# Down stage of an AdaLN block: raw blocks landing in their high and low places, loads further ahead, masks loaded first

## The chip, the cores and the metric

One Trainium2 chip, one core. The metric is device time in microseconds of one launch; before the change it is 1778.89 us, the median of three runs (1774.51 to 1784.38).

## The reference

```python
x = L0_attn_data                                  # (4, 512, 1024) f32
mod = (silu(c) @ wmod).reshape(4, 6, 1, -1)       # sa, ca, ga, sb, cb, gb
# ga, gb: sign kept, magnitude at least 0.25
h = layernorm(x) * (1 + ca) + sa
x = x + ga * (h @ (weight * block_mask).T)        # mask in blocks of 32 x 32
h = layernorm(x) * (1 + cb) + sb
w1, w2, w3 = dequant_nf4(...)                     # hidden size 2752
x = x + gb * ((silu(h @ w1.T) * (h @ w2.T)) @ w3.T)
```

## The kernel before

Every f32 product is made of three matmuls of high and low parts (high x high, high x low, low x high). The attention stage runs over 16 tiles of 128 tokens, after the modulation rows, the block masks and the masked weight are made. The up stage runs over 21 chunks of 128 hidden units and a tail of 64, four blocks of 512 tokens each, and stores h and the decoded w3 in DRAM. The down stage is a Strassen-like scheme of seven block products ("m6", "m2", ...), each of eight tiles of 11 x 3 matmuls. For each tile a block sum S of h, and for each product a block sum T of w3 in 11 chunks, is read from DRAM; VectorE adds two raw blocks where the sum has two, ScalarE copies the high part, VectorE subtracts to get the low part. Raw blocks of T pass through two buffers, raw blocks of S through two pairs, high and low parts of S through two more. The next product's T chunks are made during the eight tiles of the current one, by the list UNITS; SyncE issues every load in program order, each raw load after the low part that frees its buffer.

Of the kernel before, what the change touches and what calls it, by code (L numbers as in the profile page):

```python
# [51 lines left out]
UNITS = [(0, 1), (2,), (3, 4), (5, 6), (7, 8), (9,), (10,), ()]  # L52
# [13 lines left out]
def adaln_kernel(nc, cT, x, w12q, w12s, w3q, w3s, wT, maskT, wmod, out):  # L66
# [36 lines left out]
    def x_slot(t):  # L103
# [12 lines left out]
    chunk_kb = [[128, 132, 156] + [4 * i for i in range(4)] + [64 + 4 * i for i in range(4)],  # L116
                [16 + 4 * i for i in range(HC)]]
    TH = [[at(f"t_hi_{i}_{k}", [HALF], F32R, kb) for k, kb in enumerate(chunk_kb[i])] for i in range(2)]
    TL = [[at(f"t_lo_{i}_{k}", [HALF], F32R, kb + 2) for k, kb in enumerate(chunk_kb[i])] for i in range(2)]
    TR = [at(f"t_raw_{i}", [2, HALF], F32, 182 + 4 * i) for i in range(2)]  # L120
    SR = [[at(f"s_raw_{i}_{k}", [HC, P], F32, kb + 5.5 * k) for k in range(2)] for i, kb in enumerate((171, 140))]
    SH = [at(f"s_hi_{i}", [HC, P], F32R, kb) for i, kb in enumerate((160, 190))]
    SL = [at(f"s_lo_{i}", [HC, P], F32R, kb + 5.5) for i, kb in enumerate((160, 190))]
# [3 lines left out]
    X2 = [at(f"x2_{i}", [HALF], F32, kb) for i, kb in enumerate((60, 62, 201))]  # L127
# [52 lines left out]
    s_raw_loaded = [sem(f"s_raw_loaded_{i}") for i in range(2)]  # L180
    t_raw_loaded = [sem(f"t_raw_loaded_{i}") for i in range(2)]
    x2_loaded = [sem(f"x2_loaded_{i}") for i in range(3)]
# [95 lines left out]
    def s_loads(m):  # L278
        return 16 * sum(len(PRODUCTS[n // JT][1]) for n in range(m % 2, m + 1, 2))
# [8 lines left out]
    def t_loads(g):  # L288
        return 16 * sum(1 if one_row(n // HC) else len(PRODUCTS[n // HC][3]) for n in range(g % 2, g + 1, 2))
# [28 lines left out]
    with block:  # L318

        @block.sync  # L320
        def _(sp):
# [42 lines left out]
            load_x(1)  # L364
            for j in range(3):
                load_wmod(j)
            for j in range(2):
                load_mask(j)
            load_wmod(3)
            for j in range(2):  # L370
                load_weight(j)
            for j in range(2, 4):
                load_mask(j)
            for j in range(2, 4):
                load_weight(j)
# [4 lines left out]
            for j in range(4, 7):  # L380
                load_wmod(j)
# [91 lines left out]
            def load_s(m):  # L473
                p = m % 2
                if m >= 2:
                    sp.wait_ge(s_lo, m - 1)
                for n, (r, half) in enumerate(PRODUCTS[m // JT][1]):
                    tile = (half - 1) * TILES + (r - 1) * JT + m % JT
                    sp.dma_start(SR[p][n][:].rearrange("p c k -> p (c k)"),
                                 h_d[tile * P:(tile + 1) * P, :]).then_inc(s_raw_loaded[p], 16)  # L480

            def load_t(g):
                q, i, k = g % 2, g // HC, g % HC
                if g >= 2:
                    sp.wait_ge(t_lo, g - 1)
                blocks = PRODUCTS[i][3]
                if one_row(i):
                    row = ((blocks[0][0] - 1) * HC + k) * P
                    sp.dma_start(TR[q][:].rearrange("p a n -> p (a n)"), w3_d[row:row + P, :]).then_inc(t_raw_loaded[q], 16)
                else:  # L490
                    for n, (half, d) in enumerate(blocks):
                        row = ((half - 1) * HC + k) * P
                        sp.dma_start(TR[q][:, n, :], w3_d[row:row + P, (d - 1) * HALF:d * HALF]).then_inc(t_raw_loaded[q], 16)

            def up_io(c, cpar):
# [16 lines left out]
                if c == FULL - 1:  # L512
                    store_w3(c, 3, par[3])
                store_h(c, 3)
# [13 lines left out]
            load_t(0)  # L528
            load_t(1)
            sp.wait_ge(w3_stored, 16 * CH)  # L530
            for k in range(2):
                sp.wait_ge(h_stored[k], 16 * FULL * TPB // 2)
            load_s(0)
            load_t(2)
            load_t(3)
            load_s(1)
            for b in range(TPB):
                store_h(FULL, b)
                for g in {0: (4, 5, 6), 1: (7, 8), 2: (9, 10), 3: ()}[b]:
                    load_t(g)  # L540

            sp.wait_ge(stage_done, 1 + CH)
            sp.wait_ge(h_made, TPB * (CH + 1))
# [3 lines left out]
            def load_x2(f):  # L547
                _, r, d, j = FINALS[f]
                if f >= 3:
                    sp.wait_ge(out_made, f - 2)  # L550
                row = ((r - 1) * JT + j) * P
                sp.dma_start(X2[f % 3][:], x2_d[row:row + P, (d - 1) * HALF:d * HALF]).then_inc(x2_loaded[f % 3], 16)
# [16 lines left out]

            def down_io(m):  # L570
                i, j = m // JT, m % JT
                if m + 2 < MTILES:
                    load_s(m + 2)
                if i + 1 < len(PRODUCTS):
                    for k in UNITS[j]:
                        load_t((i + 1) * HC + k)
                if m >= 1:
                    for f in finals_of(m - 1):
                        store_out(f)
                        if f + 3 < len(FINALS):  # L580
                            load_x2(f + 3)
                        if f == 2 * JT - 1:
                            load_gates(1)

            load_gates(2)
            for f in range(3):
                load_x2(f)
            for m in range(MTILES):
                down_io(m)
            for f in finals_of(MTILES - 1):  # L590
                store_out(f)
# [30 lines left out]
        def _(act):  # L622
# [96 lines left out]
            copy_rows(0)  # L719
            copy_rows(1)  # L720
            act.wait_ge(mod_read, 2)
            input1(0)
            weight_high(0)
            weight_high(1)
# [89 lines left out]
            def s_high(m):  # L814
                p = m % 2
# [4 lines left out]
                if m >= 2:  # L820
                    act.wait_ge(m_done, m - 1)
                act.activation(SH[p][:], SR[p][0][:], ACT.Copy).then_inc(s_hi, 1)  # L822

            def t_high(i, k):
                g = i * HC + k
                if TWO_T[i]:
                    act.wait_ge(t_added, t_adds(i, k))
                else:
                    act.wait_ge(t_raw_loaded[g % 2], t_loads(g))
                if i >= 2:  # L830
                    act.wait_ge(m_done, JT * (i - 1))
                act.activation(TH[i % 2][k][:], TR[g % 2][:, 0, :], ACT.Copy).then_inc(t_hi, 1)  # L832
# [11 lines left out]
            act.wait_ge(stage_done, 1 + FULL)  # L844
            for k in range(3):
                t_high(0, k)
            act.wait_ge(w3_stored, 16 * CH)
            s_high(0)
            silu(FULL, 0, TAIL)
            for k in range(3, 6):  # L850
                t_high(0, k)
            silu(FULL, 1, TAIL)
            for k in range(6, 9):
                t_high(0, k)
            silu(FULL, 2, TAIL)
            for k in range(9, HC):
                t_high(0, k)
            silu(FULL, 3, TAIL)
            act.wait_ge(h_made, TPB * (CH + 1))
            for k in range(2):  # L860
                act.wait_ge(h_stored[k], 16 * CH * TPB // 2)
            for m in range(MTILES):
                i, j = m // JT, m % JT
                if m + 1 < MTILES:
                    s_high(m + 1)
                if m >= 1:
                    copy_product(m - 1)
                if i + 1 < len(PRODUCTS):
                    for k in UNITS[j]:
                        t_high(i + 1, k)  # L870

        @block.vector
        def _(dve):
# [189 lines left out]
            read_mod(0)  # L1063
            read_mod(1)
            mask_weight(1)
            split_weight(0)
            split_weight(1)
            low_part1(0)
            sum_mask(2)
            low_part1(1)  # L1070
            sum_mask(3)
            mask_column(1)
            block_mask(1)
            mask_weight(3)
            split_weight(2)
            split_weight(3)

            for t in range(TILES):
                if t == 0:
                    ln1_sums(2)  # L1080
                    ln1_factors(2)
                    set_aside(0)
                    gate(0)
# [85 lines left out]
            def s_add(m):  # L1169
                p = m % 2  # L1170
                if TWO_S[m // JT]:
                    dve.wait_ge(s_raw_loaded[p], s_loads(m))
                    op = ALU.add if PRODUCTS[m // JT][2] > 0 else ALU.subtract
                    dve.tensor_tensor(SR[p][0][:], SR[p][0][:], SR[p][1][:], op).then_inc(s_added, 1)  # L1174

            def s_low(m):
                p = m % 2
                dve.wait_ge(s_hi, m + 1)
                dve.tensor_tensor(SL[p][:], SR[p][0][:], SH[p][:].bitcast(F32), ALU.subtract).then_inc(s_lo, 1)  # L1179

            def t_add(i, k):
                g = i * HC + k
                if TWO_T[i]:
                    dve.wait_ge(t_raw_loaded[g % 2], t_loads(g))
                    op = ALU.add if PRODUCTS[i][4] > 0 else ALU.subtract
                    dve.tensor_tensor(TR[g % 2][:, 0, :], TR[g % 2][:, 0, :], TR[g % 2][:, 1, :], op).then_inc(t_added, 1)  # L1186

            def t_low(i, k):
                g = i * HC + k
                dve.wait_ge(t_hi, g + 1)  # L1190
                dve.tensor_tensor(TL[i % 2][k][:], TR[g % 2][:, 0, :], TH[i % 2][k][:].bitcast(F32), ALU.subtract).then_inc(t_lo, 1)
# [10 lines left out]
            def finish(f, c, m, step, op=ALU.add):  # L1202
# [5 lines left out]
                dve.wait_ge(x2_loaded[f % 3], 16 * (f // 3 + 1))  # L1208
                dve.wait_ge(c_step, step + 2)
                fin = dve.tensor_tensor(c[:, j, :], c[:, j, :], X2[f % 3][:], ALU.add)  # L1210
# [35 lines left out]
            dve.wait_ge(stage_done, 1 + FULL)  # L1246
            t_units(0, range(3))
            s_add(0)
            s_low(0)
            make_h(FULL, 0)  # L1250
            t_units(0, range(3, 6))
            make_h(FULL, 1)
            t_units(0, range(6, 9))
            make_h(FULL, 2)
            t_units(0, range(9, HC))
            t_low(0, HC - 1)
            s_add(1)
            make_h(FULL, 3)
            for m in range(MTILES):
                i, j = m // JT, m % JT  # L1260
                if m + 1 < MTILES:
# [251 lines left out]
```

## Time and profile before

| | before |
|---|---|
| median of three runs | 1778.89 us |
| profiled execution, own time | 1777.36 us |
| span of its profile | 1775.6 us |
| granted TensorE clock, mean | 0.962 |
| PE matmul busy | 1635.7 us (92%) |
| VectorE busy | 725.1 us (41%) |
| ScalarE busy | 931.7 us (52%) |
| DMA, mean | 151 GB/s |

PE is TensorE, PEld its weight loads, DVE VectorE, ACT ScalarE, SPq the queue of SyncE. L1467 to L1469 are the matmuls of the down stage, L1424 to L1426 those of the up stage, L1179 is the low part of S. The clock is a fraction of full speed. A granted clock below one makes a matmul longer, and the PE is then counted as busy for longer.

### The profile page before, as it was taken

What the parts mean: (1) busy time and instruction counts of PE and PEld (TensorE: products, weight loads), DVE (VectorE), ACT (ScalarE), POOL (GpSimd) and SP (SyncE); (2) the same over time, 40 slices, a digit from 0 to 9 for tenths busy, and PEclk for the clock granted to TensorE, in tenths of its full rate; (3) what the DMA queues carried; (4) which work ended last, traced back from release to release, by engine and by line L of the source; (5) the groups of instructions that cost most, each with busy time, mean ns of one, the idle gap of its engine ahead of it and who ended that gap; (6) DMA issues with size and microseconds to landing.
All of it is one profiled execution on the core that took longest, in us unless ns stands there. A gap on an engine that the chain in (4) does not pass through costs nothing.

```text
span 1775.6 us, 18715 instructions
## 1 busy us (share of the span) xinstructions
PE 1635.7 (92%) x7468; PEld 1334.8 (75%) x7468; DVE 725.1 (41%) x1015; ACT 931.7 (52%) x1136; POOL 9.1 (1%) x11
## 2 busy tenths in 40 slices
PE   4879999999999999999999999999199888798997
PEld 1657788888888888888888888887178776686786
DVE  3777787421221211111111122222355556566577
ACT  2345576986666666666666666663133222232320
POOL 1000000000000000000000000000000000000000
PEclk7889999999999999999999999999599999898999
DMA  9765223342232333322222223225376557666766
GB/s 374 278 238 183 105 102 112 89 123 87 86 89 91 93 91 91 92 87 86 86 87 86 87 87 92 92 63 173 128 287 251 198 178 273 211 203 213 280 224 227
DMA packets 126887, 267.30 MB, mean 151 GB/s; under 512 B 9928, under 2 KB 60488, under 8 KB 126800
## 3 DMA queue, kind: packets, MB, share of 16 engines
q1 hardware_dynamic: 126800, 266.10, 44.5%
q8 instruction: 59, 0.97, 0.2%
q14 instruction: 28, 0.23, 0.0%
HBM read 210.45 MB, written 55.61 MB: 150 GB/s over the span
## 4 chain that ended last, share of the span: by engine, by line
PE 69%; DVE 11%; DMA 10%; ACT 5%; issue 4%; SPq 1%; DVEq 0%; ACTq 0%
PE ps L1425 17%; PE ps L1424 17%; PE ps L1426 17%; DMA t_raw<-w_d 7%; PE ps L1467 3%; PE ps L1468 3%; PE ps L1469 3%; ACT s_hi L822 2%; PE ps L1348 2%; PE ps L1349 2%; PE ps L1350 2%; DVE s_raw L1174 2%; PE ps L1310 2%; DMA wmod<-wmod 1%; DVE t_raw L1186 1%
## 5 line engine op out<-in xcount | busy, mean ns | idle before, releaser
L1424 PE MATMUL ps<-ffn_in_hi,w_hi 128*128 128x512 f32 x1344 | 523.8, 390 | 0.0
L1426 PE MATMUL ps<-ffn_in_hi,w_lo 128*128 128x512 f32 x1344 | 523.0, 389 | 0.0
L1425 PE MATMUL ps<-ffn_in_lo,w_hi 128*128 128x512 f32 x1344 | 522.9, 389 | 0.0
L633 ACT ACTIVATE decoded<-decoded 128x1024 f32<-128x1024 f32 (+1 forms) x441 | 467.8, 1061 | 14.0
L1467 PE MATMUL ps<-t_hi,s_hi 128*128 128x512 f32 x616 | 250.3, 406 | 84.6 <-DVE s_lo L1179 45.5
L1424 PEld LDWEIGHTS ps<-ffn_in_hi,w_hi 128*128 128x128 f32 x1344 | 252.3, 188 | 52.5 <-DVE h_tile L1129 0.3
L1426 PEld LDWEIGHTS ps<-ffn_in_hi,w_lo 128*128 128x128 f32 x1344 | 252.2, 188 | 52.5
L1425 PEld LDWEIGHTS ps<-ffn_in_lo,w_hi 128*128 128x128 f32 x1344 | 252.3, 188 | 52.0
L882 DVE SCALAR_TENSOR_TENSOR decoded<-decoded,w_scale 128x1024 f32<-128x1024 f32 (+1 forms) x63 | 77.3, 1226 | 504.3 <-ACT decoded L633 504.3
L1468 PE MATMUL ps<-t_lo,s_hi 128*128 128x512 f32 x616 | 246.9, 401 | 0.0
L1469 PE MATMUL ps<-t_hi,s_lo 128*128 128x512 f32 x616 | 246.4, 400 | 0.0
L1467 PEld LDWEIGHTS ps<-t_hi,s_hi 128*128 128x128 f32 x616 | 120.3, 195 | 117.9 <-DVE s_lo L1179 53.5
L832 ACT ACTIVATE t_hi<-t_raw 128x512 fp32r<-128x512 f32 x77 | 48.6, 632 | 270.8 <-DVE t_raw L1186 209.3
L765 ACT ACTIVATE silu_g<-ps 128x512 f32<-128x512 f32 (+1 forms) x88 | 52.4, 596 | 253.2 <-PE ps L1426 250.9
L822 ACT ACTIVATE s_hi<-s_raw 128x1408 fp32r<-128x1408 f32 x56 | 77.1, 1376 | 127.1 <-DVE s_raw L1174 77.2
L1129 DVE TENSOR_TENSOR h_tile<-silu_g,ps 128x512 f32<-128x512 f32 x84 | 57.6, 686 | 210.8 <-ACT silu_g L765 210.8
L1469 PEld LDWEIGHTS ps<-t_hi,s_lo 128*128 128x128 f32 x616 | 120.0, 195 | 26.1
L1468 PEld LDWEIGHTS ps<-t_lo,s_hi 128*128 128x128 f32 x616 | 120.5, 196 | 25.0
L1179 DVE TENSOR_TENSOR s_lo<-s_raw,s_hi 128x1408 fp32r<-128x1408 f32 x56 | 91.0, 1626 | 110.2 <-ACT s_hi L822 110.2
L1348 PE MATMUL ps<-attn_w_hi,attn_in_hi 128*128 128x512 f32 x256 | 104.0, 406 | 3.7 <-DVE attn_w_lo L1053 3.4
L668 ACT ACTIVATE modulated<-ps,mod 128x128 f32<-128x128 f32 x224 | 81.6, 466 | 40.1 <-PE ps L1310 36.1
L1349 PE MATMUL ps<-attn_w_lo,attn_in_hi 128*128 128x512 f32 x256 | 102.3, 400 | 0.0
(101 smaller groups left out, 1204.0 us busy)
## 6 DMA issues: line engine op xcount, KB each, us to landing
s_raw<-h_d SPq DMA_DIRECT2D x96, 704.0 KB, 5.8
wmod<-wmod SPq DMA_DIRECT2D x12, 2048.0 KB, 11.2
h_d<-h_tile SPq DMA_DIRECT2D x88, 256.0 KB, 2.6
t_raw<-w_d SPq DMA_DIRECT2D x88, 256.0 KB, 4.0
codes<-w12q SPq DMA_DIRECT2D x41, 512.0 KB, 3.7
w_d<-decoded SPq DMA_DIRECT2D x22, 512.0 KB, 4.0
t_raw<-w_d SPq DMA_DIRECT2D x22, 512.0 KB, 3.9
w_scale<-w3s SPq DMA_DIRECT2D x43, 256.0 KB, 5.3
```

Of the source, the lines that this page charges most:

```text
L633: act.activation(ACC[npar][0:rows, :], src[0:rows, :], ACT.Prelu, bias=bias, scale=sign, alpha=slope).then_inc(line_ready, 1)
L668: ins = act.activation(dst[:, c, :], ps[:, src + c // 4, (c % 4) * P:(c % 4 + 1) * P], ACT.Identity, bias=mods[:, b, c:c + 1], scale=mods[ ...
L822: act.activation(SH[p][:], SR[p][0][:], ACT.Copy).then_inc(s_hi, 1)
L1179: dve.tensor_tensor(SL[p][:], SR[p][0][:], SH[p][:].bitcast(F32), ALU.subtract).then_inc(s_lo, 1)
L1348: pe.matmul(acc, AH[par][:, c, :], WH[:, c, cols], start=(c == 0), stop=False)
L1349: pe.matmul(acc, AH[par][:, c, :], WL[:, c, cols], start=False, stop=False)
L1424: pe.matmul(acc, RH[ring][:, k, :], HH[:, b, k, :], start=(k == 0), stop=False)
L1425: pe.matmul(acc, RH[ring][:, k, :], HL[:, b, k, :], start=False, stop=False)
L1426: last = pe.matmul(acc, RL[ring][:, k, :], HH[:, b, k, :], start=False, stop=(k == C - 1))
L1467: pe.matmul(acc, SH[p][:, k, :], TH[i % 2][k][:], start=(k == 0), stop=False)
L1468: pe.matmul(acc, SH[p][:, k, :], TL[i % 2][k][:], start=False, stop=False)
L1469: last = pe.matmul(acc, SL[p][:, k, :], TH[i % 2][k][:], start=False, stop=(k == HC - 1))
```

## The change

T raw blocks now land at the address of the high and low parts of their chunk (both blocks in 4 KB, high over the one, low over the other), and S raw blocks at the address of the high and low parts of one of four slots. T chunks are loaded two at a time, one unit for each of the first six tiles of the product before; S is loaded three tiles ahead. The first S is loaded before the last store of the up stage; T chunks of the first product and the second S are loaded during the tail. High and low parts of S are made two tiles ahead, T units one tile after their load. The first eight tiles wait each for their own part of the tail of h instead of for all of it. Residual rows have six buffers instead of three. In the front all four mask pieces are loaded ahead of the modulation weights, wmod pieces 4 and 5 ahead of the wait for the second block mask, and the orders on VectorE, ScalarE and TensorE follow.

```diff
-UNITS = [(0, 1), (2,), (3, 4), (5, 6), (7, 8), (9,), (10,), ()]
+UNITS = [(0, 1), (2, 3), (4, 5), (6, 7), (8, 9), (10,)]
...
-    chunk_kb = [[128, 132, 156] + [4 * i for i in range(4)] + [64 + 4 * i for i in range(4)],
-                [16 + 4 * i for i in range(HC)]]
+    chunk_kb = [[128, 132, 140, 144, 148, 156, 0, 4, 8, 12, 64], [16 + 4 * i for i in range(HC)]]
...
-    TR = [at(f"t_raw_{i}", [2, HALF], F32, 182 + 4 * i) for i in range(2)]
-    SR = [[at(f"s_raw_{i}_{k}", [HC, P], F32, kb + 5.5 * k) for k in range(2)] for i, kb in enumerate((171, 140))]
-    SH = [at(f"s_hi_{i}", [HC, P], F32R, kb) for i, kb in enumerate((160, 190))]
-    SL = [at(f"s_lo_{i}", [HC, P], F32R, kb + 5.5) for i, kb in enumerate((160, 190))]
+    TR = [[at(f"t_raw_{i}_{k}", [2, HALF], F32, kb) for k, kb in enumerate(chunk_kb[i])] for i in range(2)]
+    slot_kb = (176, 160, 187, 68)
+    SH = [at(f"s_hi_{i}", [HC, P], F32R, kb) for i, kb in enumerate(slot_kb)]
+    SL = [at(f"s_lo_{i}", [HC, P], F32R, kb + 5.5) for i, kb in enumerate(slot_kb)]
+    SR = [at(f"s_raw_{i}", [2, HC, P], F32, kb) for i, kb in enumerate(slot_kb)]
...
-    X2 = [at(f"x2_{i}", [HALF], F32, kb) for i, kb in enumerate((60, 62, 201))]
+    X2 = [at(f"x2_{i}", [HALF], F32, kb) for i, kb in enumerate((171, 173, 60, 62, 199, 201))]
...
# SyncE, front
+            for j in range(4):
+                load_mask(j)
             for j in range(3):
                 load_wmod(j)
-            for j in range(2):
-                load_mask(j)
+            load_weight(0)
             load_wmod(3)
-            for j in range(2):
+            for j in range(1, 4):
                 load_weight(j)
-            for j in range(2, 4):
-                load_mask(j)
-            for j in range(2, 4):
-                load_weight(j)
+            load_wmod(4)
+            load_wmod(5)
             sp.wait_ge(mask_step, MASK_STEPS + 2)
...
# SyncE, loads of the down stage
             def load_s(m):
-                p = m % 2
-                if m >= 2:
-                    sp.wait_ge(s_lo, m - 1)
+                p = m % 4
+                if m >= 4:
+                    sp.wait_ge(m_done, m - 3)
...
-            def load_t(g):
-                q, i, k = g % 2, g // HC, g % HC
-                if g >= 2:
-                    sp.wait_ge(t_lo, g - 1)
+            def load_t(i, u):
+                if i >= 2:
+                    sp.wait_ge(m_done, JT * (i - 1))
...
# SyncE, last chunk of the up stage, then the turn
                 if c == FULL - 1:
                     store_w3(c, 3, par[3])
+                    load_s(0)
                 store_h(c, 3)
...
-            load_t(0)
-            load_t(1)
+            sp.wait_ge(stage_done, 1 + FULL)
+            for u in range(3):
+                load_t(0, u)
             sp.wait_ge(w3_stored, 16 * CH)
-            for k in range(2):
-                sp.wait_ge(h_stored[k], 16 * FULL * TPB // 2)
-            load_s(0)
-            load_t(2)
-            load_t(3)
             load_s(1)
-            for b in range(TPB):
+            store_h(FULL, 0)
+            for u in range(3, len(UNITS)):
+                load_t(0, u)
+            for b in range(1, TPB):
                 store_h(FULL, b)
-                for g in {0: (4, 5, 6), 1: (7, 8), 2: (9, 10), 3: ()}[b]:
-                    load_t(g)
-
             sp.wait_ge(stage_done, 1 + CH)
-            sp.wait_ge(h_made, TPB * (CH + 1))
+            load_s(2)
             for k in range(2):
                 sp.wait_ge(h_stored[k], 16 * CH * TPB // 2)
...
             def down_io(m):
                 i, j = m // JT, m % JT
-                if m + 2 < MTILES:
-                    load_s(m + 2)
-                if i + 1 < len(PRODUCTS):
-                    for k in UNITS[j]:
-                        load_t((i + 1) * HC + k)
-                if m >= 1:
-                    for f in finals_of(m - 1):
...
+                if m + 3 < MTILES:
+                    load_s(m + 3)
+                if i + 1 < len(PRODUCTS) and j < len(UNITS):
+                    load_t(i + 1, j)
+                if m >= 2:
+                    finish_io(m - 2)
...
# ScalarE, turn and down stage
-            act.wait_ge(h_made, TPB * (CH + 1))
-            for k in range(2):
-                act.wait_ge(h_stored[k], 16 * CH * TPB // 2)
             for m in range(MTILES):
                 i, j = m // JT, m % JT
-                if m + 1 < MTILES:
-                    s_high(m + 1)
+                if m + 2 < MTILES:
+                    s_high(m + 2)
+                if i + 1 < len(PRODUCTS) and 1 <= j <= len(UNITS):
+                    for k in UNITS[j - 1]:
+                        t_high(i + 1, k)
                 if m >= 1:
                     copy_product(m - 1)
-                if i + 1 < len(PRODUCTS):
-                    for k in UNITS[j]:
-                        t_high(i + 1, k)
...
# VectorE, turn and down stage
-            dve.wait_ge(stage_done, 1 + FULL)
-            t_units(0, range(3))
             s_add(0)
             s_low(0)
+            t_units(0, range(6))
+            s_add(1)
             make_h(FULL, 0)
-            t_units(0, range(3, 6))
+            s_low(1)
+            t_units(0, (6, 7))
             make_h(FULL, 1)
-            t_units(0, range(6, 9))
+            t_units(0, (8, 9))
             make_h(FULL, 2)
-            t_units(0, range(9, HC))
+            t_units(0, (10,))
             t_low(0, HC - 1)
-            s_add(1)
             make_h(FULL, 3)
             for m in range(MTILES):
                 i, j = m // JT, m % JT
-                if m + 1 < MTILES:
-                    s_low(m + 1)
+                if m + 2 < MTILES:
+                    s_add(m + 2)
+                if i + 1 < len(PRODUCTS):
+                    if 1 <= j <= len(UNITS):
+                        t_units(i + 1, UNITS[j - 1])
+                    elif j == JT - 1:
+                        t_low(i + 1, HC - 1)
                 if m >= 1:
                     use_product(m - 1)
-                if i + 1 < len(PRODUCTS):
-                    t_units(i + 1, UNITS[j])
-                    if j == JT - 1:
-                        t_low(i + 1, HC - 1)
                 if m + 2 < MTILES:
-                    s_add(m + 2)
+                    s_low(m + 2)
...
# TensorE, front: mask sums first; pieces 4 and 5 ahead of the second weight half
+                    modulation(4)
+                    modulation(5)
                     pe.wait_ge(w_lo, 4)
                     attend_half(0, 1)
-                    modulation(4)
-                    modulation(5)
...
# TensorE, down stage
                 pe.wait_ge(s_lo, m + 1)
-                if m == 0:
-                    pe.wait_ge(h_made, TPB * (CH + 1))
+                if m < 8:
+                    pe.wait_ge(h_made, TPB * CH + m // 2 + 1)
```

## Rows read from the trace of the kernel before

**Rows 1.** Costliest groups, the first matmul of the down stage: busy, mean ns | idle before.

```profile
L1467 PE MATMUL ps<-t_hi,s_hi 128*128 128x512 f32 x616 | 250.3, 406 | 84.6 <-DVE s_lo L1179 45.5
```

**Rows 2.** Chain that ended last, 1265 to 1420 us: start us, us, what.

```profile
1278.36 0.61 DVE h_tile L1127
...
1298.70 1.64 DVE s_lo L1179
1300.38 0.80 PE ps L1467
```

**Rows 3.** Windows: length, busy us (instructions) of each engine, clock, DMA share, GB/s.

```profile
50.00:60.00 10.00, 7.60 (x42) 6.15 (x40) 8.03 (x6) 3.97 (x9) 0.00 (x0) 1.00 0.01 2
...
1325.00:1776.00 451.00, 401.55 (x1682) 324.98 (x1680) 278.52 (x313) 116.92 (x135) 0.00 (x0) 0.95 0.65 227
...
1680.00:1720.00 40.00, 40.00 (x179) 33.10 (x178) 26.90 (x28) 9.33 (x9) 0.00 (x0) 1.00 0.59 215
```

More of the change, by code:

```diff
@@ L179, in adaln_kernel @@
     w3_stored = sem("w3_stored")
-    s_raw_loaded = [sem(f"s_raw_loaded_{i}") for i in range(2)]
-    t_raw_loaded = [sem(f"t_raw_loaded_{i}") for i in range(2)]
-    x2_loaded = [sem(f"x2_loaded_{i}") for i in range(3)]
+    s_raw_loaded = [sem(f"s_raw_loaded_{i}") for i in range(4)]
+    t_raw_loaded = [sem(f"t_raw_loaded_{i}") for i in range(len(UNITS))]
+    x2_loaded = [sem(f"x2_loaded_{i}") for i in range(len(X2))]
     out_stored = sem("out_stored")
@@ L278, in s_loads @@
     def s_loads(m):
-        return 16 * sum(len(PRODUCTS[n // JT][1]) for n in range(m % 2, m + 1, 2))
+        return 16 * sum(len(PRODUCTS[n // JT][1]) for n in range(m % 4, m + 1, 4))
     def one_row(i):
@@ L286, in t_adds, with t_loads @@
         return sum(HC for n in range(i) if TWO_T[n]) + (k + 1 if TWO_T[i] else 0)
-    def t_loads(g):
-        return 16 * sum(1 if one_row(n // HC) else len(PRODUCTS[n // HC][3]) for n in range(g % 2, g + 1, 2))
+    def t_loads(i, u):
+        return 16 * sum(len(UNITS[u]) * (1 if one_row(n) else len(PRODUCTS[n][3])) for n in range(i + 1))
     C_OPS = {"m6": 0, "m2": 1, "m4": 3, "m1": 2, "m3": 3, "m7": 1, "m5": 6}
@@ L379, in _ @@
             load_x(EXTRA)
-            for j in range(4, 7):
-                load_wmod(j)
+            load_wmod(6)
             load_early(0)
@@ L473, in load_s @@
             def load_s(m):
-                p = m % 2
-                if m >= 2:
-                    sp.wait_ge(s_lo, m - 1)
-                for n, (r, half) in enumerate(PRODUCTS[m // JT][1]):
+                p = m % 4
+                if m >= 4:
+                    sp.wait_ge(m_done, m - 3)
+                blocks = PRODUCTS[m // JT][1]
+                for n, (r, half) in enumerate(blocks):
                     tile = (half - 1) * TILES + (r - 1) * JT + m % JT
-                    sp.dma_start(SR[p][n][:].rearrange("p c k -> p (c k)"),
+                    sp.dma_start(SR[p][:, 1 - n].rearrange("p c k -> p (c k)"),
                                  h_d[tile * P:(tile + 1) * P, :]).then_inc(s_raw_loaded[p], 16)
-            def load_t(g):
-                q, i, k = g % 2, g // HC, g % HC
-                if g >= 2:
-                    sp.wait_ge(t_lo, g - 1)
+            def load_t(i, u):
+                if i >= 2:
+                    sp.wait_ge(m_done, JT * (i - 1))
                 blocks = PRODUCTS[i][3]
[L487 to L493, printed above, removed]
+                for k in UNITS[u]:
+                    if one_row(i):
+                        row = ((blocks[0][0] - 1) * HC + k) * P
+                        sp.dma_start(TR[i % 2][k][:].rearrange("p a n -> p (a n)"), w3_d[row:row + P, :]).then_inc(t_raw_loaded[u], 16)
+                    else:
+                        for n, (half, d) in enumerate(blocks):
+                            row = ((half - 1) * HC + k) * P
+                            sp.dma_start(TR[i % 2][k][:, 1 - n, :], w3_d[row:row + P, (d - 1) * HALF:d * HALF]).then_inc(t_raw_loaded[u], 16)
             def up_io(c, cpar):
@@ L548, in load_x2 @@
                 _, r, d, j = FINALS[f]
-                if f >= 3:
-                    sp.wait_ge(out_made, f - 2)
+                if f >= len(X2):
+                    sp.wait_ge(out_made, f - len(X2) + 1)
                 row = ((r - 1) * JT + j) * P
-                sp.dma_start(X2[f % 3][:], x2_d[row:row + P, (d - 1) * HALF:d * HALF]).then_inc(x2_loaded[f % 3], 16)
+                sp.dma_start(X2[f % len(X2)][:], x2_d[row:row + P, (d - 1) * HALF:d * HALF]).then_inc(x2_loaded[f % len(X2)], 16)
             def store_out(f):
@@ L568, in finals_of, with finish_io @@
                 return [f for f in range(len(FINALS)) if FINALS[f][0] == name and FINALS[f][3] == j]
+            def finish_io(m):
+                for f in finals_of(m):
+                    store_out(f)
+                    if f + len(X2) < len(FINALS):
+                        load_x2(f + len(X2))
+                    if f == 2 * JT - 1:
+                        load_gates(1)
             def down_io(m):
                 i, j = m // JT, m % JT
-                if m + 2 < MTILES:
-                    load_s(m + 2)
-                if i + 1 < len(PRODUCTS):
-                    for k in UNITS[j]:
-                        load_t((i + 1) * HC + k)
-                if m >= 1:
-                    for f in finals_of(m - 1):
[L579 to L583, printed above, removed]
+                if m + 3 < MTILES:
[4 more added lines that the diff above has]
+                    finish_io(m - 2)
+            load_s(3)
+            load_t(1, 0)
             load_gates(2)
-            for f in range(3):
+            for f in range(len(X2)):
                 load_x2(f)
-            for m in range(MTILES):
+            for m in range(1, MTILES):
                 down_io(m)
-            for f in finals_of(MTILES - 1):
-                store_out(f)
+            finish_io(MTILES - 2)
+            finish_io(MTILES - 1)
             sp.wait_ge(out_stored, 16 * len(FINALS))
@@ L719, in _ @@
             copy_rows(0)
+            weight_high(0)
             copy_rows(1)
+            weight_high(1)
             act.wait_ge(mod_read, 2)
             input1(0)
-            weight_high(0)
-            weight_high(1)
             input1(1)
@@ L814, in s_high @@
             def s_high(m):
-                p = m % 2
+                p = m % 4
                 if TWO_S[m // JT]:
@@ L819, in s_high @@
                     act.wait_ge(s_raw_loaded[p], s_loads(m))
-                if m >= 2:
-                    act.wait_ge(m_done, m - 1)
-                act.activation(SH[p][:], SR[p][0][:], ACT.Copy).then_inc(s_hi, 1)
+                act.activation(SH[p][:], SR[p][:, 1], ACT.Copy).then_inc(s_hi, 1)
             def t_high(i, k):
-                g = i * HC + k
                 if TWO_T[i]:
@@ L828, in t_high @@
                 else:
[L829 to L832, printed above, removed]
+                    act.wait_ge(t_raw_loaded[k // 2], t_loads(i, k // 2))
+                act.activation(TH[i % 2][k][:], TR[i % 2][k][:, 1, :], ACT.Copy).then_inc(t_hi, 1)
             def copy_product(m):
@@ L842, in copy_product @@
                 act.activation(dst[:, j, :], ps[:, m % 8, :], ACT.Copy).then_inc(m_copied, 1)
-            act.wait_ge(stage_done, 1 + FULL)
-            for k in range(3):
+            s_high(0)
+            for k in range(6):
                 t_high(0, k)
-            act.wait_ge(w3_stored, 16 * CH)
-            s_high(0)
+            s_high(1)
             silu(FULL, 0, TAIL)
-            for k in range(3, 6):
+            for k in (6, 7):
                 t_high(0, k)
             silu(FULL, 1, TAIL)
-            for k in range(6, 9):
+            for k in (8, 9):
                 t_high(0, k)
             silu(FULL, 2, TAIL)
-            for k in range(9, HC):
-                t_high(0, k)
+            t_high(0, 10)
             silu(FULL, 3, TAIL)
-            act.wait_ge(h_made, TPB * (CH + 1))
-            for k in range(2):
-                act.wait_ge(h_stored[k], 16 * CH * TPB // 2)
             for m in range(MTILES):
                 i, j = m // JT, m % JT
-                if m + 1 < MTILES:
-                    s_high(m + 1)
+                if m + 2 < MTILES:
[3 more added lines that the diff above has]
+                        t_high(i + 1, k)
                 if m >= 1:
                     copy_product(m - 1)
-                if i + 1 < len(PRODUCTS):
-                    for k in UNITS[j]:
-                        t_high(i + 1, k)
         @block.vector
@@ L1062, in _ @@
             block_mask(0)
[L1063 to L1068, printed above, removed]
             sum_mask(2)
-            low_part1(1)
             sum_mask(3)
@@ L1073, in _ @@
             block_mask(1)
+            read_mod(0)
+            mask_weight(1)
+            split_weight(0)
+            read_mod(1)
+            split_weight(1)
+            low_part1(0)
             mask_weight(3)
+            low_part1(1)
             split_weight(2)
@@ L1081, in _ @@
                     ln1_factors(2)
+                    gate(0)
                     set_aside(0)
-                    gate(0)
                 elif t == 1:
@@ L1169, in s_add @@
             def s_add(m):
-                p = m % 2
+                p = m % 4
                 if TWO_S[m // JT]:
@@ L1173, in s_add @@
                     op = ALU.add if PRODUCTS[m // JT][2] > 0 else ALU.subtract
-                    dve.tensor_tensor(SR[p][0][:], SR[p][0][:], SR[p][1][:], op).then_inc(s_added, 1)
+                    dve.tensor_tensor(SR[p][:, 1], SR[p][:, 1], SR[p][:, 0], op).then_inc(s_added, 1)
             def s_low(m):
-                p = m % 2
+                p = m % 4
                 dve.wait_ge(s_hi, m + 1)
-                dve.tensor_tensor(SL[p][:], SR[p][0][:], SH[p][:].bitcast(F32), ALU.subtract).then_inc(s_lo, 1)
+                dve.tensor_tensor(SL[p][:], SR[p][:, 1], SH[p][:].bitcast(F32), ALU.subtract).then_inc(s_lo, 1)
             def t_add(i, k):
-                g = i * HC + k
                 if TWO_T[i]:
-                    dve.wait_ge(t_raw_loaded[g % 2], t_loads(g))
+                    dve.wait_ge(t_raw_loaded[k // 2], t_loads(i, k // 2))
                     op = ALU.add if PRODUCTS[i][4] > 0 else ALU.subtract
-                    dve.tensor_tensor(TR[g % 2][:, 0, :], TR[g % 2][:, 0, :], TR[g % 2][:, 1, :], op).then_inc(t_added, 1)
+                    raw = TR[i % 2][k]
+                    dve.tensor_tensor(raw[:, 1, :], raw[:, 1, :], raw[:, 0, :], op).then_inc(t_added, 1)
             def t_low(i, k):
-                g = i * HC + k
-                dve.wait_ge(t_hi, g + 1)
-                dve.tensor_tensor(TL[i % 2][k][:], TR[g % 2][:, 0, :], TH[i % 2][k][:].bitcast(F32), ALU.subtract).then_inc(t_lo, 1)
+                dve.wait_ge(t_hi, i * HC + k + 1)
+                dve.tensor_tensor(TL[i % 2][k][:], TR[i % 2][k][:, 1, :], TH[i % 2][k][:].bitcast(F32), ALU.subtract).then_inc(t_lo, 1)
             def t_units(i, units):
@@ L1207, in finish @@
                 dve.tensor_tensor(c[:, j, :], c[:, j, :], GB[gate_slot(f)][:], ALU.mult).then_inc(c_step, 1)
-                dve.wait_ge(x2_loaded[f % 3], 16 * (f // 3 + 1))
+                dve.wait_ge(x2_loaded[f % len(X2)], 16 * (f // len(X2) + 1))
                 dve.wait_ge(c_step, step + 2)
-                fin = dve.tensor_tensor(c[:, j, :], c[:, j, :], X2[f % 3][:], ALU.add)
+                fin = dve.tensor_tensor(c[:, j, :], c[:, j, :], X2[f % len(X2)][:], ALU.add)
                 fin.then_inc(out_made, 1)
@@ L1359, in sum_partitions @@
                 pe.matmul(ps[:, MASK_BANK, cols], GROUP[:], MCOL[:, cols], start=True, stop=True).then_inc(mask_summed, 1)
+            sum_partitions(0)
+            sum_partitions(1)
             modulation(0)
             modulation(1)
-            pe.wait_ge(consts_made, 2)
             turn_mod(0, 0)
             modulation(2)
-            sum_partitions(0)
             modulation(3)
@@ L1376, in _ @@
                     attend_half(0, 0)
-                    sum_partitions(1)
                     attend_half(1, 0)
+                    modulation(4)
+                    modulation(5)
                     pe.wait_ge(w_lo, 4)
                     attend_half(0, 1)
-                    modulation(4)
-                    modulation(5)
                 else:
@@ L1453, in down_tile @@
             def down_tile(m):
-                i, j, p = m // JT, m % JT, m % 2
+                i, j, p = m // JT, m % JT, m % 4
                 pe.wait_ge(s_lo, m + 1)
-                if m == 0:
-                    pe.wait_ge(h_made, TPB * (CH + 1))
+                if m < 8:
+                    pe.wait_ge(h_made, TPB * CH + m // 2 + 1)
                 elif m >= 8:
```

## The prediction

> TensorE sets the end, and the change acts where it starves. Between the up and the down stage it idles 84.6 - 45.5 = 39 us ahead of the first down matmul [rows 1]. The first down tile waits for the last h_tile, made at 1278.36 us because VectorE comes to it only after eleven T chunks that pass through two raw buffers; the third tile starts at 1300.4 us, after its s_lo [rows 2]. Inside the down stage 45.5 us more go to waits for s_lo [rows 1].
>
> At the turn, S of tile 0 is now loaded before the up stage ends, six T chunks during its tail, and tile 0 needs only the first tail block of h, so TensorE should go on at about 1240 us. Tile 2 waits for an S that is loaded only after the last h_tile; with about 10 us from there for load, sum, high and low part I put its start near 1263 us instead of 1300: 37 us.
>
> In a full stretch 179 matmuls take 40 us [rows 3], 0.224 us each, so a tile of 33 takes 7.4 us, and the 54 tiles left 400 us; they took from 1300 to about 1768, 468. Loads three tiles ahead and low parts two ahead should recover most of the 68 us. The same bytes in 53 us less are 227 x 451 / 398 = 257 GB/s, where 227 took a DMA share of 0.65, and VectorE's 278.5 us of work fits into 398 [rows 3]. I count 53 us.
>
> In the front, the DMA engines idle from 50 to 60 us [rows 3]; wmod pieces 4 and 5 fill that, but the first modulations come later. I count 6 us.
>
> Sum: 37 + 53 + 6 = 96, so 1683 us.
>
> The strongest way to the other side: loads collide, T chunks land late for each product, VectorE stalls on them in order, so that nothing is gained, 3 us more go on each of six products and 7 in front, which ends near 1804 us.
>
> I predict 1683 us, between 1664 and 1708, with chances of 0.96 for faster, 0.02 for within 0.5% and 0.02 for slower.

## The result, and the profile after

| | before | after |
|---|---|---|
| median | 1779.68 us (4 runs, 1774.51 to 1784.38) | 1678.28 us (4 runs, 1676.94 to 1678.34) |
| ratio, with its 95% interval | | 0.9429 [0.9402, 0.9456] |
| span of the profiled execution | 1775.6 us | 1676.5 us |
| granted TensorE clock, mean | 0.962 | 0.986 |

The kernel is 5.7% faster. The page after, its busy times and three lines of its 40 slices (a slice is 41.9 us here):

```profile
PE 1612.4 (96%) x7468; PEld 1322.5 (79%) x7468; DVE 723.2 (43%) x1015; ACT 929.4 (55%) x1136; POOL 10.6 (1%) x11
...
PE   2889999999999999999999999999988999999998
...
PEclk9899999999999999999999999999999999999999
DMA  9864422343232333223333222333369758958855
```

The engines run as many instructions as before, and VectorE and ScalarE are busy as long. TensorE is busy 23 us less, in good part because fewer of its matmuls run at a low clock, and 76 us less of the span is idle.

Among the costliest groups after, this is the first matmul of the down stage, the line to compare with [rows 1]:

```profile
L1456 PE MATMUL ps<-t_hi,s_hi 128*128 128x512 f32 x616 | 242.1, 393 | 11.4 <-DVE t_lo L1180 5.9
```

The pause at the turn, 39 us before, is 0.9 us, and the waits for s_lo are 4.7 us instead of 45.5. All that is left of either kind lies in the first tiles, as the timeline of TensorE shows (start us, us, what, idle before and its releaser):

```profile
1234.51 0.47 PE L1456 MATMUL ps<-t_hi,s_hi 128*128 128x512 f32 x1 [0.86 <-issue]
...
1241.83 0.56 PE L1456 MATMUL ps<-t_hi,s_hi 128*128 128x512 f32 x1 [3.66 <-DVE t_lo L1180]
...
1262.91 0.79 PE L1456 MATMUL ps<-t_hi,s_hi 128*128 128x512 f32 x1 [3.89 <-DVE s_lo L1169]
...
1280.35 0.50 PE L1456 MATMUL ps<-t_hi,s_hi 128*128 128x512 f32 x1 [0.76 <-DVE s_lo L1169]
```

The third tile starts at 1262.91 us, where [rows 2] have 1300.38. From there to the last matmul, the windows of before and of after (columns as in [rows 3]):

```profile
1300.00:1768.00 468.00, 426.17 (x1782) 345.23 (x1782) 289.66 (x321) 126.74 (x148) 0.00 (x0) 0.96 0.65 230
```

```profile
1263.00:1670.00 407.00, 405.86 (x1782) 335.27 (x1782) 290.55 (x323) 126.89 (x151) 0.00 (x0) 1.00 0.77 271
```

The same 1782 matmuls take 61 us less: idle time falls from 41.8 to 1.1 us, and busy time from 426.2 to 405.9 us at a clock of 1.00 instead of 0.96. Not all of these 20 us are clock. In the full timeline of before 79 of the matmuls start more than 0.3 us after the one ahead of them though neither of the two had waited, in that of after 6. Over the 0.227 us of a full stretch that is 15.0 and 1.2 us in all, so about 14 of the 61 us are faster matmuls. This is how such a stretch begins in before, and then the window of 4 us with its clock (0.50):

```profile
1459.26 0.80 PE L1467 MATMUL ps<-t_hi,s_hi 128*128 128x512 f32 x1 [4.51 <-DVE s_lo L1179]
1459.85 0.63 PE L1468 MATMUL ps<-t_lo,s_hi 128*128 128x512 f32 x1
1460.28 0.63 PE L1469 MATMUL ps<-t_hi,s_lo 128*128 128x512 f32 x1
```

```profile
1459.00:1463.00 4.00, 3.74 (x9) 2.98 (x10) 3.38 (x6) 0.63 (x1) 0.00 (x0) 0.50 0.03 12
```

By stage, the two traces give this sum (up stage begins at 296.3 and 290.0 us; last matmul starts at 1767.5 and 1669.2 us, and is taken to end 0.4 us later):

| stretch | before | after | less |
|---|---|---|---|
| start to the up stage | 296.3 | 290.0 | 6.3 |
| up stage to the third down tile | 1004.1 | 972.9 | 31.2 |
| third down tile to the last matmul | 467.5 | 406.7 | 60.8 |
| last matmul to the end | 7.7 | 6.9 | 0.8 |

The main loop of the up stage lasts 921.5 us in both traces, from its first matmul to the start of its last. The 31.2 us lie at the turn: from the end of the up stage's tail to the third down tile it is 60.6 us before and 29.4 us after.

### The profile page after: what moved, and what is told of

The parts are those of the page before. It is cut to its first block, busy times and chain, and to the rows that moved or that the text cites. A ratio compares the mean times of both kernels' runs of the same rounds, so it can differ in the third digit from the quotient of the medians.

```text
span 1676.5 us, 18604 instructions
## 1 busy us (share of the span) xinstructions
PE 1612.4 (96%) x7468; PEld 1322.5 (79%) x7468; DVE 723.2 (43%) x1015; ACT 929.4 (55%) x1136; POOL 10.6 (1%) x11
## 4 chain that ended last, share of the span: by engine, by line
PE 87%; DVE 4%; DMA 4%; ACT 3%; SPq 1%; issue 1%; DVEq 0%; ACTq 0%
PE ps L1414 18%; PE ps L1415 18%; PE ps L1413 18%; PE ps L1456 8%; PE ps L1457 8%; PE ps L1458 8%; PE ps L1338 2%; PE ps L1340 2%; PE ps L1339 2%; DMA wmod<-wmod 2%; PE ps L1300 2%; DMA s_raw<-h_d 1%; ACT modulated L668 1%; PE ps L1283 1%; ACT early_decoded L646 1%
## 5 line engine op out<-in xcount | busy, mean ns | idle before, releaser
L1456 PE MATMUL ps<-t_hi,s_hi 128*128 128x512 f32 x616 | 242.1, 393 | 11.4 <-DVE t_lo L1180 5.9
L1457 PE MATMUL ps<-t_lo,s_hi 128*128 128x512 f32 x616 | 241.1, 391 | 0.0
L1458 PE MATMUL ps<-t_hi,s_lo 128*128 128x512 f32 x616 | 241.1, 391 | 0.0
L1456 PEld LDWEIGHTS ps<-t_hi,s_hi 128*128 128x128 f32 x616 | 116.3, 189 | 39.4 <-DVE t_lo L1180 8.8
L1458 PEld LDWEIGHTS ps<-t_hi,s_lo 128*128 128x128 f32 x616 | 116.5, 189 | 24.4
L1457 PEld LDWEIGHTS ps<-t_lo,s_hi 128*128 128x128 f32 x616 | 116.5, 189 | 23.7
L1340 PE MATMUL ps<-attn_w_hi,attn_in_lo 128*128 128x512 f32 x256 | 100.5, 393 | 0.0
```

The costliest lines, as they stand in the source:

```text
L1340: last = pe.matmul(acc, AL[par][:, c, :], WH[:, c, cols], start=False, stop=(c == C - 1))
L1456: pe.matmul(acc, SH[p][:, k, :], TH[i % 2][k][:], start=(k == 0), stop=False)
L1457: pe.matmul(acc, SH[p][:, k, :], TL[i % 2][k][:], start=False, stop=False)
L1458: last = pe.matmul(acc, SL[p][:, k, :], TH[i % 2][k][:], start=False, stop=(k == HC - 1))
```

## What held the down stage of before

The chain of waits of the kernel before, inside the down stage, in order of time (start us, us, what):

```profile
1430.79 6.20 DMA t_raw<-w_d
1437.01 0.69 DVE t_raw L1186
1437.70 0.61 DVE t_lo L1191
1438.33 0.32 SPq L493
1438.69 3.91 DMA t_raw<-w_d
1442.63 0.70 DVE t_raw L1186
...
1443.89 1.37 ACT s_hi L822
1445.29 0.51 DVE s_lo L1179
...
1449.03 0.69 DVE t_raw L1186
```

TensorE is not in it. VectorE makes the low part of one T chunk, only then is the next chunk loaded into the freed raw buffer (3.91 us), summed, and after it come the parts of S and the use of a product. From one t_raw sum (1437.01) to that of a tile later (1449.03) it is 12.0 us, where TensorE needs 7.5 for the tile. Not every tile is like this one: the 54 tiles from the third on take 8.7 us on average (467.5 / 54), and between 7.5 and 12.7 us each. Most of the long ones stand where VectorE sums chunks of two blocks for the next product; these sums run from 1350 to 1632 us. Theory A is that this round of T, here and at the turn, was the main cause. Its rivals: B, the depth of the S loads; C, at the turn, the wait of the first tile for the whole tail of h.

## Experiments

The first five change the kernel after, whose median is 1678.28 us. "Gives back" is the median less that.

### T paced again inside the down stage

Each chunk of the products after the first is loaded only after the low part of the chunk two before it, and it is again summed and split in the tile that loads it, after the product is used.

```diff
+PACED = [(0, 1), (2,), (3, 4), (5, 6), (7, 8), (9,), (10,), ()]
...
-                for k in UNITS[u]:
+                for k in units[u]:
+                    if i >= 1:
+                        sp.wait_ge(t_lo, i * HC + k - 1)
...
# ScalarE; VectorE likewise with t_units
-                if i + 1 < len(PRODUCTS) and 1 <= j <= len(UNITS):
-                    for k in UNITS[j - 1]:
-                        t_high(i + 1, k)
                 if m >= 1:
                     copy_product(m - 1)
+                if i + 1 < len(PRODUCTS):
+                    for k in PACED[j]:
+                        t_high(i + 1, k)
```

> The changed kernel with the T side of products 1 to 6 undone: a T chunk is loaded only after the low part of the chunk two before it is made, by the old list of units, and is summed and split in the same tile as it is loaded, after the product is used. S stays at four slots, three tiles ahead, low parts two ahead. Theory A (inside the down stage the time was lost in the round of load, sum, low part, next load of T, which in the chain of before took about 11.5 us for a tile of 7.5 us): s_lo comes late again, 40 to 65 us of the 61 saved behind the third tile come back, 1718 to 1743 us. Rival B (S was loaded too near; its depth gave the time): nothing comes back, 1678 to 1685 us.

Measured: 1724.35 us, ratio to before 0.9692 [0.9672, 0.9712]; it gives back 46.1 us. The waits of TensorE in the down stage (waited for: us in total, times, longest):

```profile
PE ps L1458 <- DVE s_lo L1172: 36.7, 13, 6.1
PE ps L1458 <- DVE t_lo L1183: 5.1, 4, 2.1
```

Its chain shows the round again:

```profile
1421.00 0.61 DVE t_lo L1183
1421.62 0.32 SPq L495
1421.99 4.99 DMA t_raw<-w_d
1427.00 0.70 DVE t_raw L1179
```

What TensorE waits for is s_lo, though S is loaded three tiles ahead. The name in the wait is that of the last step of the round, not of what made it late. Theory A holds, B alone does not. The edit puts back two things together, the wait of the load and the use of a chunk in the tile that loads it; which share each has was not tried.

### S near again

```diff
                 if m >= 4:
                     sp.wait_ge(m_done, m - 3)
+                if m >= 2:
+                    sp.wait_ge(s_lo, m - 1)
...
-                if m + 3 < MTILES:
-                    load_s(m + 3)
+                if m + 2 < MTILES:
+                    load_s(m + 2)
...
-                if m + 2 < MTILES:
-                    s_high(m + 2)
+                if m >= 1 and m + 1 < MTILES:
+                    act.wait_ge(m_done, m)
+                    s_high(m + 1)
...
# VectorE: s_low(m + 1) first in the round, s_add(m + 2) last
```

> The changed kernel with the S side of the down stage undone: a raw S is loaded two tiles ahead and after the low part of the tile two before it, its high part waits for the end of the tile before the last, its low part is made one tile ahead, in the old order. T stays as changed. Theory A (T was the round that cost): nearly the same, 1678 to 1690 us. Rival B (depth of S): 40 to 60 us come back, 1718 to 1738 us.

Measured: 1687.75 us, ratio to before 0.9492 [0.9478, 0.9506]; it gives back 9.5 us. TensorE waits 6.4 us for t_lo, and for s_lo:

```profile
PE ps L1458 <- DVE s_lo L1171: 9.1, 5, 4.3
```

The chain goes through a single load of S, at a time when the DMA engines are full (window from 1259 to 1271 us: share 1.03, 391 GB/s):

```profile
1259.89 11.28 DMA s_raw<-h_d
1271.19 1.64 DVE s_raw L1166
...
1276.00 0.79 PE ps L1458
```

Depth of S is worth 9.5 us where T is free, a fifth of what the T round costs inside the stage.

### The first tile waits for the whole tail of h

```diff
-                if m < 8:
-                    pe.wait_ge(h_made, TPB * CH + m // 2 + 1)
+                if m == 0:
+                    pe.wait_ge(h_made, TPB * (CH + 1))
```

> The changed kernel, but tile 0 of the down stage waits again for the whole tail of h; the tiles 1 to 7 have no wait of their own. The last h_tile ends at about 1251 us in the trace after, so TensorE would pause from 1233.7 to 1251.2 and do tiles 0 and 1 at full pace. Theory A (the turn is set by when T and S are ready): tile 2 starts at about 1267 instead of 1263, 1681 to 1683 us. Rival C (the wait for all of h was what the turn cost): 17 us come back, 1695 us.

Measured: 1681.0 us, ratio to before 0.9458 [0.9442, 0.9474]; it gives back 2.7 us. TensorE's only wait in the down stage:

```profile
PE ps L1456 <- issue: 17.2, 1, 17.2
```

A pause of 17.2 us costs 2.7 us. The waits for t_lo and s_lo of the kernel after (5.9 and 4.7 us) are gone: TensorE starts late and finds all ready. The third tile starts at 1267.95 us, 5.0 us later, and the stretch behind it takes 404.1 us instead of 406.7. Theory C falls for the changed kernel; on the kernel before it was not tried alone.

### T paced at the turn

Only the loads of the first product's chunks wait again; all orders stay. (Each chunk also gets a load counter of its own.)

```diff
                 for k in UNITS[u]:
+                    if i == 0 and k >= 2:
+                        sp.wait_ge(t_lo, k - 1)
```

> The changed kernel, but the eleven T chunks of the first product are loaded each only after the low part of the chunk two before it; all orders and the later products stay. Theory A (eleven chunks through a round of load, sum and low part held the last h_tile and so the turn): chunks come every 2.5 to 4.5 us, the last low part at 1250 to 1262 us, and the third tile 8 to 15 us later, 1686 to 1693 us. Rival C (only the wait for all of h mattered): no change, 1678 us.

Measured: 1699.9 us, ratio to before 0.9562 [0.9548, 0.9576]; it gives back 21.6 us. I had expected 8 to 15. Its chain:

```profile
1213.82 6.22 DMA t_raw<-w_d
1220.07 0.69 DVE t_raw L1178
1220.76 0.61 DVE t_lo L1182
1221.39 3.16 DMA t_raw<-w_d
...
1225.89 3.29 DMA t_raw<-w_d
...
1272.40 0.69 DVE h_tile L1119
```

A chunk takes about 4.5 us, the upper end of what I expected, and the loads of S and the stores of h stand in the same queue between the chunks, so the last h_tile ends at 1273.1 us instead of 1251.1, and every later load with it. My estimate counted the chunks alone, and let them overlap more.

### T paced in both places

The edits of the first and the fourth experiment together.

> The changed kernel with both T restorations together: chunks of the first product and of all later ones are loaded only after the low part of the chunk two before. Alone they gave back 46 us (inside the stage) and 21.6 us (at the turn). Theory A (one cause, the T round, in two separate places, whose costs add): 1678 + 46 + 22 = 1746 us, within 1738 to 1752. Rival (they hide each other, because a late start of the stage gives the later products' T time to catch up): 1724 to 1732 us.

Measured: 1745.74 us, ratio to before 0.9812 [0.9797, 0.9827]; it gives back 67.5 us, and the two alone 46.1 + 21.6 = 67.7. They add. TensorE waits 34.8 us for s_lo, 13.5 us for t_lo and 14.4 us ahead of the first down tile.

### The front alone, on the kernel before

The loads are given here by name and in order, as a short form of the edit.

```diff
# SyncE (order of the loads)
-x0 x1 wmod0-2 mask0-1 wmod3 weight0-1 mask2-3 weight2-3 | wait for block mask 2 | x2 x3 extra wmod4-6
+x0 x1 mask0-3 wmod0-2 weight0 wmod3 weight1-3 wmod4 wmod5 | wait for block mask 2 | x2 x3 extra wmod6
# and the front's orders on VectorE, ScalarE and TensorE, as in the change
```

> The kernel before with the front part of the change alone (masks first, two more modulation pieces ahead of the wait for the second block mask, the orders that go with them). The traces show the up stage beginning at 290.0 instead of 296.3 us. Theory A (the front and the down stage add): 6.3 us less than the kernel before, near 1771.4 us. Rival (the gain of the front is part of run to run scatter, or is swallowed by the turn): no difference, 1777.7 us.

Measured: 1771.2 us, ratio to before 0.9958 [0.9943, 0.9972]; it is 7.4 us faster than the kernel before (1778.6 beside it), by the interval between 5.0 and 10.1 us. The waits of TensorE in the down stage:

```profile
PE ps L1464 <- DVE s_lo L1177: 42.9, 19, 4.6
PE ps L1464 <- issue: 39.3, 1, 39.3
```

The up stage starts at 289.6 us, about as in the kernel after, and the two losses of the down stage stand as before: the front and the down stage add.

## Why the time came out as it did, and which steps of the forecast held

The change took the kernel from 1779.68 to 1678.28 us; the forecast was 1683 us, 1664 to 1708.

**The main cause** is the round that the chunks of T went through (T is the block sum of w3 that a product multiplies, S a tile's block sum of h): a raw chunk was loaded only after the low part of the chunk two before had been made. One round with everything that VectorE does between took 12.0 us, in a slow tile, where TensorE needs 7.5; on average the 54 tiles from the third on took 8.7 us. With this pacing put back into the changed kernel, in the down stage and at the turn, it took 1745.74 us, so 67.5 of the 101 us hang on it: 46.1 us inside the stage and 21.6 us at the turn, each measured alone. Inside the stage the chunks were then also used in the tile that loaded them, as before the change, and that was not tried apart. Landing the raw blocks in the place of their own high and low parts gives every chunk a buffer of its own, and the load no longer waits for VectorE. VectorE's own waits for these loads, from the third tile to the last matmul, fell from 59.2 to 23.0 us (before, then after):

```profile
DVE t_raw L1186 <- DMA t_raw<-w_d: 59.2, 20, 4.6
DVE t_raw L1176 <- DMA t_raw<-w_d: 23.0, 15, 4.6
```

The Trainium skill, "DMA: Bandwidth & Descriptors", section "Anatomy of one DMA", gives a DMA about 2.0 us that do not shrink with its size, beside its bytes at 436 GB/s, for the queue that GpSimd feeds. By that, an estimate, 512 KB take 3.2 us. The loads here are issued by SyncE, and the trace agrees all the same: with T paced at the turn, chunks of 512 KB, each a single load there, took 3.16 and 3.29 us in the chain, and 3.4 us in the median of all eleven. Such a fixed part is what a round of dependent loads pays each time; no run here varied the size of a load to show it apart.

**TensorE idles 39 us at the turn, and tile 0 now needs only the first tail block of h.** The idle time did go, to 0.9 us. The other reason given, that the last h_tile came only after eleven T chunks through two raw buffers, held: with the pacing put back there the last h_tile ended at 1273.1 us instead of 1251.1. The early start was worth little. With tile 0 waiting again for the whole tail, TensorE paused 17.2 us and the kernel took 1681.0 us, 2.7 us more. Tile 2 is bound by its S, which is loaded after the last h_tile, so an early start of tiles 0 and 1 is mostly waited away. What counts at the turn is when the last h_tile is made, and that is set by the T chunks ahead of it.

**The third tile starts near 1263 us instead of 1300, 37 us for the turn.** It started at 1262.91, and that it met the forecast start is luck. The forecast had TensorE go on at 1240 us, where the up stage's tail ends on the timeline of before; the changed kernel is 6.3 us ahead of that timeline from the up stage on, so on that timeline the third tile started at 1269.2 us. The turn itself gave 31.2 us, and the term of 37 us was 6 us too large. It had 10 us from the last h_tile to the third tile, which took 11.8 us (1251.14 to 1262.91), and so it put the last h_tile at 1253 us; on the timeline of before that one ended at 1257.4. Ahead of the last h_tile the chain goes through two loads for which the forecast had no time of their own. The second S, queued behind six T chunks, took 10.29 us. The last five chunks were issued only after the store of the first h tail, at 1234.8 us, and VectorE stood 4.54 us for them, as the next lines of the kernel after show (chain, then timeline of VectorE).

```profile
1219.22 10.29 DMA s_raw<-h_d
```

```profile
1240.48 0.69 DVE L1176 TENSOR_TENSOR t_raw<-t_raw 128x512 f32<-128x512 f32 x1 [4.54 <-DMA t_raw<-w_d]
```

**53 of 68 us inside the stage.** At full pace TensorE needs 400 us for what took it 468, and 53 of the 68 us between them were forecast to go. It was 60.8: 467.5 us from the third tile to the last matmul became 406.7. The forecast held back 15 us for waits that did not come, as DMA moved 271 GB/s at a share of 0.77 (257 GB/s had been worked out) and VectorE's 290.6 us fitted into 407. Idle time fell 40.7 us and the busy time of the same 1782 matmuls 20.3 us; about 14 us of it, nearly a quarter of what this stretch gained, is clock, which the forecast did not tell apart from the waits. After a wait of 4.51 us the matmuls of before started 0.43 us apart at a granted clock of 0.50, and in a full stretch they start 0.23 us apart, which are the levels of 1.2 and 2.4 GHz. Not every wait brought the low level: after one of 0.93 us the next matmuls started 0.23 us apart. The Trainium skill, "TensorE: Matmul & The Clock Gate", Part 1, names the same two levels, the lower one for an idle array; the trace agrees in both levels.

**Loads three tiles ahead and low parts two ahead recover the time inside the stage.** Right as a list of what changed, wrong as a cause if S is meant. With the S side put back near, the kernel took 1687.75 us, 9.5 us more, against 46.1 us for T. The waits before were all named s_lo, which is only the last link of VectorE's round; with T paced and S three tiles ahead they were still named s_lo, 36.7 us of them.

**6 us in the front.** The front alone made the kernel before 7.4 us faster (1771.2 us), and the traces show 6.3 us.

**The way to the other side**, loads that collide and T chunks late for each product, did not come: after 1250 us TensorE waits for no t_lo. The errors of the sum nearly cancelled, 6 us too much at the turn and 8 us too little inside the stage, so that 1683 us came this near is in part luck.

What stays open: between 1771.2 us (front alone on the kernel before) and 1745.74 us (all but the T pacing) lie 25.5 us, for the depth of S, the wait for h, the first S loaded early and the orders. Alone, two of these gave 9.5 and 2.7 us against the changed kernel. The traces of the two kernels, whose spans differ by 20.1 us, say where it lies: 4.3 us at the turn (60.0 against 55.7 us from the end of the up stage's tail to the third down tile) and 15.4 us behind the third tile (464.3 against 448.9). So while T is paced the early S and the wait for h are worth little at the turn, and most of it belongs to S's depth or the orders inside the stage; which of them was not tried.

## What to carry to other kernels

Where an engine waits for the last step of a chain, follow the chain one whole round and compare the round with the consumer's time for one tile; here 12.0 against 7.5 us named T, while the list of waits named S, and a run with only T paced again settled it. If the raw data and its two halves have the same size, let the raw data land where the halves will be: it costs no memory and takes the buffer out of the round. An early start that runs into the next late operand is worth almost nothing, as 17.2 us of pause that cost 2.7 us show.

## What the runs showed that I had not expected

In the front the first attention matmul starts later after the change (61.4 us, 52.2 before), and TensorE waits 20.9 us for the mask sums, which now stand ahead of the modulations in its order. Still the up stage begins 6.3 us sooner. TensorE's waits for the normed rows are 8.3 us and those for wmod 7.9 us. Before, the three (mask sums, normed rows, wmod) were 6.2, 14.1 and 14.8 us: 35.1 us against 37.1, so waiting moved from one name to another. The windows up to the start of the up stage, of before and of after:

```profile
0.00:296.00 296.00, 248.47 (x1425) 193.75 (x1426) 197.17 (x411) 142.50 (x279) 9.12 (x11) 0.92 0.54 200
```

```profile
0.00:290.00 290.00, 244.17 (x1427) 192.18 (x1428) 196.12 (x412) 142.47 (x280) 10.63 (x11) 0.95 0.56 204
```

Of the 6 us, idle time has 1.7 (47.5 to 45.8 us) and busy time 4.3, at a mean clock of 0.95 instead of 0.92. Much of this gain is thus shorter busy time at a higher clock, not shorter waits; I had expected it from the DMA engines' idle stretch alone.
